# A decoder layer on one core: the softmax shifts reach q's stack by a ScalarE copy instead of a transfer, and the scores lead by two units instead of three

## The chip, the cores and the metric

One core of one Trainium2 chip runs the kernel. The metric is the device time of one execution in microseconds (us); the kernel before takes 220.78 us (median of 3 runs, 220.52 to 220.98). Its work runs on TensorE (PE in the profile; PEld is its weight load), VectorE (DVE), ScalarE (ACT), GpSimd (POOL) and the queue of SyncE (SP), which only issues transfers. Each engine takes its instructions in the order written and waits on semaphores that others raise.

## The reference

A decoder layer on x of 4 batches, 256 tokens and 256 columns:

```
x = layernorm(x + attention(x))        # 32 heads of 8, sliding window of 128
x = layernorm(x + routed(x))           # 4 experts, chosen by the token's id, up, silu, down with ctx
x = layernorm(x + int8_linear(x))      # rows of x and of the weight rounded to 8 bits
```

The attention is what matters here. With blocks of 128 queries, each block sees its own keys up to the query itself and the keys of the block before within the window:

```
scores = einsum('bhnrd,bhncd->bhnrc', qb, kw) / sqrt(8)
scores = where(valid, scores, finfo.min)
out    = einsum('bhnrc,bhncd->bhnrd', softmax(scores), vw)
```

The softmax subtracts each query's largest score. That value, with its sign turned, is called the shift below.

## The kernel before, in words

**Stacks.** q and k are computed in f32 and written as three bf16 parts each. The parts lie one below the other in `qs` and `ks`, 72 rows (`STACK`) for one head, so that one bf16 matmul over 72 rows gives a score of nearly f32 precision. A stack holds 16 heads of one batch; there are 8 stacks and 3 slots (`SLOTS`). They are filled by transfers through DRAM (`spread`), which the SP queue issues (L315 to L329, and the loop from L355).

**Units.** A unit is 4 heads of one batch, `NU` = 32 in all, and the main loop does one unit a step. Four things happen to a unit:

1. Scores, on PE: `scores_both` (two heads at a time, L906, into bank `s_both`) and `scores_own` (four heads, L923, into bank `s_own`), both with the triangular mask added by a matmul of `identb` and `tri`. DVE takes the largest of each row (`max_both`, `max_own`, L609), three reductions a unit.
2. The shift: POOL splits it into two bf16 halves (`split`, L427), PE turns the 128x8 block by two matmuls with the identity (`turn_shift`, L942), the result goes to rows that belong to q's stack.
3. `logits` (L960): the scores again, transposed (keys on partitions), with the shift added by extra rows of the stacks; ACT takes the exponential (L497) of all three banks `lg` in one instruction.
4. `weigh` (L980): the probabilities times the values, on PE, summed for two units in columns 0 to 255 of bank `obank`. After every second unit ACT copies them out (`copy_out`, L500), PE turns them (`turn_out`, L1003, into columns 256 to 511 of the same bank), and DVE divides by the sums (`normalise`, L626).

`lg` exists once, so the logits of a unit wait for the exponential of the unit before.

**The shift's way before.** The turned shift lands in 8 rows of `s_both`, beside the scores. DVE copies it to `shift_rows` (L624), and ACT's queue issues a transfer of 4 KB that puts the two rows of each head below q's 72 (L484), where two rows of ones in `ks` meet them. So the logits take 74 rows. `scores_both` of a later unit waits for the DVE copy (L913), since it writes the same bank.

**The order in a step.** The order is written out by hand. With `LEAD` = 3, step u does on PE: `scores_both` (first half) and `scores_own` of unit u + 3, in odd steps `turn_out`, `logits` of u, `turn_shift` of u + 2, `scores_both` (second half) of u + 3, `weigh` of u - 1, and then what is due of the later stages: projections, expert matmuls (L1068, L1081, L1101, L1112) and the int8 linear. Three units are scored ahead of the loop, with the value products (L863) for tiles 3 to 7 between them. The logits' third bank is done first in the first 14 steps, in matmuls 64 columns wide, and last after that, in matmuls 32 wide.

**ACT's order** in step u is: exponential of u, in even steps `copy_out`, the transfer of unit u + 2's shift, then copies and activations of the later stages. **DVE's** is: the first maximum of u + 3, in odd steps `normalise`, the other maxima with later stages' work between, and the shift's copy at the end. **SP** waits in its loop for the shift's copy of unit u (L358) and then issues what belongs to u.

Of the kernel before, what the change touches and what calls it, by code (L numbers as in the profile page):

```python
# [17 lines left out]
F32 = mybir.dt.float32  # L18
# [6 lines left out]
P = 128  # L25
# [3 lines left out]
W = 128  # L29
# [31 lines left out]
SHIFT = STACK  # L61
DEEP = SHIFT + 2

LEAD = 3
# [16 lines left out]
def decoder_layer(nc, xT, x, tok, wqT, wkT, wvT, woT, ctxT, ffw, ffb, out):  # L81
    with ExitStack() as ctx:  # L82
# [18 lines left out]
        onesb = sb("onesb", [P, 2 * SLOTS * HT * T // P], BF16)  # L101
# [11 lines left out]
        shift_rows = sb("shift_rows", [2 * UH, 4, T], BF16)  # L113
# [41 lines left out]
        v_banks = [obank[:, :], ca[:, :], cb[:, :]]  # L155
        shiftT = s_both[0:2 * UH, 2 * WIN:2 * WIN + T // 2].bitcast(BF16)
        turned = obank[:, T:2 * T]

# [9 lines left out]
        onesb_made = sem("onesb_made")  # L168
# [22 lines left out]
        shift_stacked = [sem(f"shift_stacked{i}") for i in range(4)]  # L191
# [113 lines left out]

        part_made = [part1_made, part2_made, part3_made]
# [8 lines left out]
        def stack(eng, st, t):  # L315
# [3 lines left out]
            eng.wait_ge(parts_out[t][m][b], 16 * NPART)  # L319
            if st >= SLOTS:  # L320
                eng.wait_ge(logits_done, US * (st - SLOTS + 1))
# [10 lines left out]
        def _(sp):  # L332
# [5 lines left out]
            sp.wait_ge(onesb_made, 1)  # L338
            sp.dma_start(ks[SHIFT:SHIFT + 2, :, :, :].rearrange("p a h n -> p (a h n)"), onesb[:, :]).then_inc(rows_stacked, 16)
# [52 lines left out]
        def _(pool):  # L392
            pool.memset(ident[:, :], 0.0).then_inc(zeroed, 1)
            pool.memset(onesb[:, :], 1.0).then_inc(onesb_made, 1)
            pool.wait_ge(zeroed, 1)
# [6 lines left out]
            pool.wait_ge(zeroed, 2)  # L402
            for n, sign in ((0, 1), (1, -1)):
                pool.affine_select(out=tri[:, n, :], in_=tri[:, n, :], pattern=[[sign, P]], compare_op=ALU.is_ge,
                                   fill=NEG, base=0, channel_multiplier=-sign).then_inc(tri_made, 1)
            for at in (0, AT_ODD):
# [5 lines left out]
            for i, value in enumerate((ROUND, -ROUND)):  # L412
                pool.memset(rounding[:, i:i + 1], value).then_inc(rounding_made, 1)
            pool.wait_ge(consts_made, 2)

# [42 lines left out]
        def _(act):  # L458
# [27 lines left out]
            for t in range(NT):  # L486
                if t == 6:
                    stack_shift(0)
                act.wait_ge(v_done, t + 1)
                v = v_banks[t % 3][:, 0:D].rearrange("p (h two d) -> p h two d", two=2, d=DK)  # L490
# [754 lines left out]
```

## Time and profile before

| what | value |
|---|---|
| median of 3 runs | 220.78 us |
| the profiled execution's own time | 221.2 us |
| its span | 219.4 us |
| PE busy | 191.8 us, 87% |
| DVE busy | 139.2 us, 63% |
| ACT busy | 85.9 us, 39% |
| POOL busy | 60.8 us, 28% |
| mean granted clock of TensorE | 0.955 of full speed |

The span is the time from the first to the last instruction of the profiled execution; its own time has 1.8 us around that. Busy shares are means over stages that differ: projections until about 21 us, scores ahead of the loop until 33 us, the 32 steps until about 170 us, and the tail of the last batch, in which a chain of matmuls and norms runs to the end.

### The profile page before, as it was taken

The page shows a single profiled execution, that of the slowest core. Times are in us where ns is not written, and L with a number is a line of the kernel's source. Part 1 is how long each engine was busy: PE and PEld are TensorE (multiplying, and loading weights), DVE is VectorE, ACT ScalarE, POOL GpSimd, SP SyncE. Part 2 cuts the span into 40 slices and gives each one's busy share as a digit, 9 for nine tenths or more (in the row PEclk, how much of TensorE's full clock was granted, in tenths as well). Part 3 has the DMA queues.
Part 4 walks back from the last instruction along what each step waited for, and adds up shares of the span by engine and source line. Part 5 has one row for each costly group of instructions (what it writes and reads, how often), then busy time and mean ns, then how long its engine had stood idle before and what let it go on. Part 6 is the DMA issues. An engine that isn't in the chain of part 4 may idle for free. (4 is left out here: it accounts for less than half of the span.)

```text
span 219.4 us, 8328 instructions
## 1 busy us (share of the span) xinstructions
PE 191.8 (87%) x3546; PEld 141.5 (64%) x3546; DVE 139.2 (63%) x339; ACT 85.9 (39%) x114; POOL 60.8 (28%) x120
## 2 busy tenths in 40 slices
PE   7999787989989969899999979999997977999730
PEld 3445555857757647788787847778875754888610
DVE  3377445488677674834675398478737249677864
ACT  2467122345555433534723454366335430103030
POOL 8000001021231130600350055036205207556331
PEclk9999997699999996999999999999999999999965
DMA  6736363753345345364352331000010000100101
GB/s 180 247 105 191 103 185 113 215 193 109 111 99 158 110 126 157 114 167 106 114 144 55 96 104 23 4 4 5 4 52 3 1 0 3 48 0 0 45 4 48
DMA packets 14966, 19.45 MB, mean 89 GB/s; under 512 B 1746, under 2 KB 13138, under 8 KB 13778
## 3 DMA queue, kind: packets, MB, share of 16 engines
q1 hardware_dynamic: 12978, 17.75, 28.0%
q10 hardware_dynamic: 1952, 1.18, 1.7%
q8 instruction: 28, 0.46, 0.9%
q14 instruction: 8, 0.07, 0.1%
HBM read 14.55 MB, written 4.19 MB: 85 GB/s over the span
## 5 line engine op out<-in xcount | busy, mean ns | idle before, releaser
L497 ACT ACTIVATE probs<-lg 128x1536 f32<-128x1536 f32 x32 | 46.4, 1451 | 65.6 <-PE lg L887 65.6
L609 DVE TENSOR_REDUCE negmax<-s_both 128x2 f32<-128x320 f32 x64 | 31.3, 490 | 43.8 <-PE s_both L887 40.1
L434 POOL CAST shift<-negmax 128x8 bf16<-128x8 f32 x32 | 13.8, 431 | 111.3 <-DVE negmax L609 111.3
L916 PE MATMUL s_both<-ks,qs 72*32 72x160 bf16 x512 | 23.7, 243 | 9.3 <-DVE shift_rows L624 5.6
L894 PE MATMUL lg<-qs,ks 74*32 74x160 bf16 (+6 forms) x912 | 28.1, 223 | 0.4 <-DMA qs<-shift_rows 0.4
L887 PE MATMUL lg<-tri,identb 128*32 128x128 bf16 (+1 forms) x356 | 23.9, 228 | 0.6 <-issue 0.6
L894 PEld LDWEIGHTS lg<-qs,ks 74*32 74x32 bf16 (+1 forms) x912 | 20.4, 99 | 5.5 <-issue 3.3
L916 PEld LDWEIGHTS s_both<-ks,qs 72*32 72x32 bf16 x512 | 11.4, 96 | 19.2 <-issue 11.7
L995 PE MATMUL obank<-probs,v_aug 128*32 128x256 f32 x256 | 22.3, 398 | 0.0
L609 DVE TENSOR_REDUCE negmax<-s_own 128x4 f32<-128x512 f32 x32 | 21.9, 683 | 0.6 <-PE s_own L887 0.5
L419 POOL TENSOR_TENSOR rstd<-veps,half 128x2 f32<-128x2 f32 (+1 forms) x14 | 9.5, 676 | 35.2 <-DVE veps L679 35.2
L887 PE MATMUL s_both<-tri,identb 128*32 128x128 bf16 x256 | 17.9, 228 | 0.0
L1081 PE MATMUL cb<-ctx_sb,am 128*128 128x256 f32 x64 | 15.2, 386 | 0.0
L1068 PE MATMUL cb<-xm,ctx_sb 128*128 128x256 f32 x64 | 15.1, 384 | 0.0
L998 PE MATMUL obank<-probs,v_aug 128*32 128x128 f32 x256 | 14.9, 282 | 0.0
L887 PEld LDWEIGHTS lg<-tri,identb 128*32 128x32 bf16 (+1 forms) x356 | 14.1, 98 | 0.8 <-issue 0.8
L894 PE MATMUL s_own<-ks,qs 72*32 72x96 bf16 (+5 forms) x376 | 13.7, 207 | 0.0
L998 PEld LDWEIGHTS obank<-probs,v_aug 128*32 128x32 f32 x256 | 11.4, 113 | 3.3 <-issue 0.2
L1081 PEld LDWEIGHTS cb<-ctx_sb,am 128*128 128x128 f32 x64 | 11.7, 190 | 2.1 <-issue 0.8
L1068 PEld LDWEIGHTS cb<-xm,ctx_sb 128*128 128x128 f32 x64 | 11.7, 190 | 1.9 <-issue 0.6
L887 PE MATMUL s_own<-tri,identb 128*32 128x128 bf16 (+1 forms) x94 | 12.2, 246 | 0.0
L633 DVE RECIPROCAL rden<-obank 128x16 f32<-128x16 f32 x16 | 4.1, 256 | 12.4 <-PE obank L1009 11.7
(145 smaller groups left out, 356.9 us busy)
## 6 DMA issues: line engine op xcount, KB each, us to landing
qs<-spread SPq DMA_DIRECT2D x24, 192.0 KB
ks<-spread SPq DMA_DIRECT2D x24, 192.0 KB
spread<-parts SPq DMA_DIRECT2D x48, 64.0 KB, 2.9
ctx_sb<-ctxT SPq DMA_DIRECT2D x4, 256.0 KB, 4.2
x_sb<-x SPq DMA_DIRECT2D x4, 256.0 KB, 4.0
y_out<-res SPq DMA_DIRECT2D x3, 256.0 KB, 2.1
xT_sb<-xT SPq DMA_DIRECT2D x2, 256.0 KB, 3.5
xT_sb<-xT SPq DMA_DIRECT2D x1, 512.0 KB, 6.4
```

Of the source, the lines that this page charges most:

```text
L419: pool.tensor_tensor(rstd[:, k, tiles], veps[:, k, tiles], half[:, tiles], ALU.pow).then_inc(rstd_made, 1)
L434: pool.tensor_copy(hi, nm).then_inc(high_made, 1)
L497: nc.scalar.activation(probs[:, u % 3, :], lg[:, :, :].rearrange("p a b -> p (a b)"), ACT.Exp, scale=SCALE).then_inc(probs_made, 1)
L609: dve.tensor_reduce(dst, scores, AX.X, ALU.max, negate=True).then_inc(max_taken, 1)
L633: dve.reciprocal(rden[:, :].rearrange("p (n h) -> p n h", n=NB), tr[:, :, :, DK]).then_inc(den_inv, 1)
L887: mm = pe.matmul(place(g), identb[:, g * wide:(g + 1) * wide], moving, start=False, stop=True, skip_group_check=True)
L894: pe.matmul(place[g * wide:(g + 1) * wide, cols], stationary[:, g * wide:(g + 1) * wide], moving[:, cols], start=first, stop=False, skip_g ...
L916: pe.matmul(s_both[g * Q4:(g + 1) * Q4, n * WIN:(n + 1) * WIN], q[:, 2 * half_of_heads + n, W + g * Q4:W + (g + 1) * Q4], k[:, 2 * half_of ...
L995: pe.matmul(obank[n * Q4:(n + 1) * Q4, 0:T], values(n, 0), probs[:, u % 3, n * T:(n + 1) * T], start=(behind == 0), stop=False, skip_group ...
L998: mm = pe.matmul(obank[n * Q4:(n + 1) * Q4, W:T], values(n, 1), probs[:, u % 3, UH * T + n * W:UH * T + (n + 1) * W], start=False, stop=Tr ...
L1068: mm = pe.matmul(UP_OUT[d][:, f * T:(f + 1) * T], ctx_sb[:, e, c, f * P:(f + 1) * P], xm[:, e, c, :], start=(c == 0 and e == 0), stop=(c = ...
L1081: mm = pe.matmul(DOWN_OUT[d][:, i * D:(i + 1) * D], am[:, e, f, i * P:(i + 1) * P], ctx_sb[:, e, f, :], start=(f == 0 and e == 0), stop=(f ...
```

## The change

ScalarE now takes the turned shift itself. `turn_shift` writes it to rows 96 to 103 of `obank`, columns 256 to 511, in f32 (an ordinary matmul with the identity instead of a transpose in bf16). ACT copies those 8 rows into rows 96 to 103 of q's stack, once for each of the unit's 4 heads, which is 8 partitions of 1024 elements (`copy_shift`). The 8 rows hold both halves of all four heads. In `ks` the rows 96 to 103 hold zeros and ones (`picked`, `pick`, `pickb`), so that each head picks its own two. The logits take 104 rows; the rows between 72 and 95 are cleared once. The DVE copy, `shift_rows` and the 32 transfers are gone.

`LEAD` becomes 2. Two units are scored ahead of the loop; the value products of tiles 5 to 7 move into steps 0 to 2. `turn_shift` of unit u + 1 moves into `logits` of step u: after the third bank in the first 14 steps, after the first bank later.

The new semaphore waits: `turn_shift` waits for `copy_out` and `normalise` of earlier units, since all three use `obank`, and `weigh` waits for the ACT copy of the shift that was turned in the same step. `scores_both` no longer waits for a copy of the shift. ACT's copy of unit u + 1's shift stands ahead of the exponential of u.

The core of the diff:

```diff
-SHIFT = STACK
-DEEP = SHIFT + 2
-LEAD = 3
+SHIFT = 96
+SHIFTS = 2 * UH
+DEEP = SHIFT + SHIFTS
+LEAD = 2
...
-        shiftT = s_both[0:2 * UH, 2 * WIN:2 * WIN + T // 2].bitcast(BF16)
+        shiftT = obank[SHIFT:SHIFT + SHIFTS, T:2 * T]
...
-            def stack_shift(u):
+            def copy_shift(u):
                 _, i, heads, _ = unit(u)
-                act.wait_ge(shift_copied, u + 1)
-                act.dma_start(qs[SHIFT:SHIFT + 2, i, heads, :], shift_rows[:, u % 4, :]).then_inc(shift_stacked[u % 4], 16)
+                act.wait_ge(shift_turned, u + 1)
+                nc.scalar.copy(qs[SHIFT:DEEP, i, heads, :], shiftT.rearrange("p (o n) -> p o n", o=1)
+                               .broadcast_to([SHIFTS, UH, T])).then_inc(shift_copied, 1)
...
             for u in range(ALL_STEPS):
+                if u + LEAD - 1 < NU:
+                    copy_shift(u + LEAD - 1)
                 if u < NU:
                     exponentials(u)
...
-            def copy_shift(u):
-                dve.wait_ge(shift_turned, u + 1)
...
-                dve.tensor_copy(shift_rows[:, u % 4, :], shiftT).then_inc(shift_copied, 1)
...
             def scores_both(u, half_of_heads):
...
-                if u >= 2:
-                    pe.wait_ge(shift_copied, u - 1)
...
             def turn_shift(u):
                 pe.wait_ge(shift_split, u + 1)
-                pe.wait_ge(max_taken, min(3 * NU, 3 * (u + 1) + 1))
-                if u >= 1:
+                step = u - LEAD + 1
+                if u == 0:
+                    pe.wait_ge(v_copied, 2)
+                else:
                     pe.wait_ge(shift_copied, u)
+                if step >= 3:
+                    pe.wait_ge(o_copied, (step - 1) // 2)
+                    pe.wait_ge(o_normed, (step - 1) // 2)
...
             def logits(u):
...
-                pe.wait_ge(shift_stacked[u % 4], 16 * (u // 4 + 1))
+                pe.wait_ge(shift_copied, u + 1)
...
                 if wide == Q2:
                     third_bank(q, k, wide)
+                    if u + LEAD - 1 < NU:
+                        turn_shift(u + LEAD - 1)
...
+                    if wide == Q4 and c == 0 and u + LEAD - 1 < NU:
+                        turn_shift(u + LEAD - 1)
...
             def weigh(u):
...
                 pe.wait_ge(probs_made, u + 1)
+                pe.wait_ge(shift_copied, min(u + 1 + LEAD, NU))
```

On PE the end of an odd step (step 5) stood so before. `lg` are the logits' banks, `s_both` takes the turned shift (L949) and the scores (L916), and L995 is the first matmul of `weigh`:

```order
L887 MATMUL lg<-tri,identb 64x4x64 x2
L894 MATMUL lg<-qs,ks 32x160 x8
L887 MATMUL lg<-tri,identb 32x4x32 x4
L894 MATMUL lg<-qs,ks 32x160 x8
L887 MATMUL lg<-tri,identb 32x4x32 x4
L949 MATMUL s_both<-identb,shift 8x128 [waits shift_copied,max_taken,shift_split]
L949 MATMUL s_both<-identb,shift 8x128
L916 MATMUL s_both<-ks,qs 32x160 [waits shift_copied,max_taken]
L916 MATMUL s_both<-ks,qs 32x160 x7
L887 MATMUL s_both<-tri,identb 32x2x2x32 x4
L995 MATMUL obank<-probs,v_aug 32x256 [waits o_normed,o_copied,probs_made]
```

The same place in the changed kernel, where L986 turns the shift (into `obank`), L945 are the scores and L1038 begins `weigh`:

```order
L918 MATMUL lg<-tri,identb 64x4x64 x2
L986 MATMUL obank<-identb,shift 8x128 [waits o_copied,o_normed,shift_copied,shift_split]
L986 MATMUL obank<-identb,shift 8x128
L925 MATMUL lg<-qs,ks 32x160 x8
L918 MATMUL lg<-tri,identb 32x4x32 x4
L925 MATMUL lg<-qs,ks 32x160 x8
L918 MATMUL lg<-tri,identb 32x4x32 x4
L945 MATMUL s_both<-ks,qs 32x160 [waits max_taken]
L945 MATMUL s_both<-ks,qs 32x160 x7
L918 MATMUL s_both<-tri,identb 32x2x2x32 x4
L1038 MATMUL obank<-probs,v_aug 32x256 [waits o_copied,o_normed,shift_copied,probs_made]
```

The two turning matmuls moved ahead of two banks of the logits and wait for `o_normed`; `weigh` waits for `shift_copied`.

On ACT the order around steps 3 and 4 was this before (L484 issues the shift's transfer, L497 is the exponential, L504 `copy_out`):

```order
L497 ACTIVATE probs<-lg 128x1536 [waits pv_done,logits_done]
L484 DMA qs<-shift_rows 2x4x256 [waits shift_copied]
L497 ACTIVATE probs<-lg 128x1536 [waits pv_done,logits_done]
L504 COPY o_sb<-obank 128x256 [waits o_turned,pv_done]
L484 DMA qs<-shift_rows 2x4x256 [waits shift_copied]
```

And in the changed kernel (L513 is the copy of the shift, L531 the exponential):

```order
L513 CAST qs<-obank 8x4x256 [waits shift_turned]
L531 ACTIVATE probs<-lg 128x1536 [waits pv_done,logits_done]
L513 CAST qs<-obank 8x4x256 [waits shift_turned]
L531 ACTIVATE probs<-lg 128x1536 [waits pv_done,logits_done]
L538 COPY o_sb<-obank 128x256 [waits o_turned,pv_done]
```

The transfer behind the exponential became a copy ahead of it.

## Rows read from the trace of the kernel before

**Rows 1.** Stretches: length, busy of PE, PEld, DVE, ACT, POOL; clock; DMA.

```profile
32.00:36.00 4.00, 2.58 (x83) 1.71 (x82) 1.93 (x5) 0.88 (x3) 0.39 (x2) 0.98 0.35 88
36.00:42.00 6.00, 5.30 (x109) 4.49 (x111) 2.78 (x7) 2.48 (x2) 0.79 (x4) 0.50 0.62 196
44.00:56.00 12.00, 10.80 (x300) 7.52 (x292) 9.16 (x27) 6.34 (x8) 2.03 (x8) 1.00 0.45 144
```

**Rows 2.** Waits of PE, 45 to 168 us: total us, times, longest.

```profile
PE s_both L916 <- DVE shift_rows L624: 3.6, 7, 1.3
PE s_both L916 <- DMA ks<-spread: 2.1, 2, 1.3
```

**Rows 3.** ACT by line and form: count, busy us, mean ns, idle before.

```profile
L504 ACT COPY o_sb<-obank 128x256 f32<-128x256 f32 x16 | 5.9, 366 | 1.6 <-PE obank L998 1.6
L474 ACT CAST parts<-obank 128x512 bf16<-128x512 f32 x2 | 1.2, 586 | 1.7 <-PE obank L853 1.7
```

**Rows 4.** Timeline of PE, step 20 (even): start us, us, what.

```profile
114.18 0.32 PE L916 MATMUL s_both<-ks,qs 72*32 72x160 bf16 x8
114.55 0.23 PE L894 MATMUL lg<-qs,ks 74*32 74x160 bf16 x1
...
114.75 0.24 PE L894 MATMUL lg<-qs,ks 74*32 74x160 bf16 x2
...
115.17 0.23 PE L887 MATMUL lg<-tri,identb 128*32 128x128 bf16 x2
115.23 0.27 PE L949 MATMUL s_both<-identb,shift 128*8 128x128 bf16 x2
115.33 0.32 PE L916 MATMUL s_both<-ks,qs 72*32 72x160 bf16 x8
...
115.54 0.60 PE L995 MATMUL obank<-probs,v_aug 128*32 128x256 f32 x8
```

**Rows 5.** Timeline of ACT: the exponentials of steps 0, 3, 6 and 20, a copy_out.

```profile
35.57 1.45 ACT L497 ACTIVATE probs<-lg 128x1536 f32<-128x1536 f32 x1 [2.98 <-PE lg L887]
...
47.47 1.45 ACT L497 ACTIVATE probs<-lg 128x1536 f32<-128x1536 f32 x1 [2.41 <-PE lg L887]
...
57.12 1.45 ACT L497 ACTIVATE probs<-lg 128x1536 f32<-128x1536 f32 x1 [0.93 <-PE lg L887]
...
115.45 1.45 ACT L497 ACTIVATE probs<-lg 128x1536 f32<-128x1536 f32 x1 [3.00 <-PE lg L887]
...
166.79 0.37 ACT L504 COPY o_sb<-obank 128x256 f32<-128x256 f32 x1
```

**Rows 6.** Timeline of PE: turn_out behind that copy.

```profile
167.21 0.44 PE L1009 MATMUL obank<-ident,o_sb 128*128 128x128 f32 x2 [1.18 <-ACT o_sb L504]
```

**Rows 7.** Timeline of PE, step 4, one of the first 14.

```profile
49.17 0.39 PE L894 MATMUL lg<-qs,ks 74*64 74x128 bf16 x8
...
49.60 0.32 PE L894 MATMUL lg<-qs,ks 74*32 74x160 bf16 x8
...
50.38 0.62 PE L995 MATMUL obank<-probs,v_aug 128*32 128x256 f32 x8
```

**Rows 8.** Timeline of PE, step 21 (odd).

```profile
119.24 0.44 PE L1009 MATMUL obank<-ident,o_sb 128*128 128x128 f32 x2
119.61 0.32 PE L894 MATMUL lg<-qs,ks 74*32 74x160 bf16 x8
...
119.82 0.31 PE L894 MATMUL lg<-qs,ks 74*32 74x160 bf16 x8
```

**Rows 9.** Timeline of DVE, step 21: the end of normalise.

```profile
120.01 0.29 DVE L636 TENSOR_TENSOR o_tok<-obank,rden 128x128 f32<-128x128 f32 x1
```

**Rows 10.** Timeline of PE ahead of the loop: a value product, units 1 and 2.

```profile
24.99 1.13 PE L863 MATMUL ca<-wv_sb,xT_sb 128*128 128x256 f32 x4
26.05 0.32 PE L916 MATMUL s_both<-ks,qs 72*32 72x160 bf16 x8
...
29.75 0.32 PE L916 MATMUL s_both<-ks,qs 72*32 72x160 bf16 x8
```

More of the change, by code:

```diff
@@ L154, in decoder_layer @@
         proj_banks = [s_both[:, :], obank[:, :], ca[:, :], cb[:, :]]
[L155 to L156 removed]
+        v_banks = [(obank, ca, cb)[t] if t < 3 else (ca, cb)[(t - 3) % 2] for t in range(NT)]
         turned = obank[:, T:2 * T]
+        shiftT = obank[SHIFT:SHIFT + SHIFTS, T:2 * T]
         in_xT = [sem(f"in_xT{i}") for i in range(KC + 1)]
@@ L337, in _ @@
             sp.dma_start(xT_sb[:, :, PAIR:N], xT_v[:, :, PAIR:N]).then_inc(in_xT[KC], 16)
-            sp.wait_ge(onesb_made, 1)
-            sp.dma_start(ks[SHIFT:SHIFT + 2, :, :, :].rearrange("p a h n -> p (a h n)"), onesb[:, :]).then_inc(rows_stacked, 16)
+            sp.wait_ge(pickb_made, 1)
+            for i in range(SLOTS):
+                sp.dma_start(ks[SHIFT:DEEP, i, :, :].rearrange("p h n -> p (h n)"), pickb[:, :]).then_inc(rows_stacked, 16)
             for n, r in ((0, 0), (1, 0), (0, 1), (0, 2), (1, 1), (1, 2)):
@@ L405, in _ @@
                                    fill=NEG, base=0, channel_multiplier=-sign).then_inc(tri_made, 1)
+            pool.wait_ge(tri_made, 2)
+            pool.memset(between(qs, 0), 0.0).then_inc(cleared, 1)
+            pool.wait_ge(cleared, 1)
             for at in (0, AT_ODD):
@@ L413, in _ @@
                 pool.memset(rounding[:, i:i + 1], value).then_inc(rounding_made, 1)
+            pool.wait_ge(rounding_made, 2)
+            pool.wait_ge(v_padded, 4)
             pool.wait_ge(consts_made, 2)
+            for i in range(1, SLOTS):
+                pool.memset(between(qs, i), 0.0).then_inc(cleared, 1)
+                pool.memset(between(ks, i), 0.0).then_inc(cleared, 1)
+            pool.wait_ge(cleared, 2 * SLOTS - 1)
             def rsqrt(k, tiles, n):
@@ L944, in turn_shift @@
                 pe.wait_ge(shift_split, u + 1)
-                pe.wait_ge(max_taken, min(3 * NU, 3 * (u + 1) + 1))
-                if u >= 1:
+                step = u - LEAD + 1
+                if u == 0:
+                    pe.wait_ge(v_copied, 2)
+                else:
                     pe.wait_ge(shift_copied, u)
+                if step >= 3:
+                    pe.wait_ge(o_copied, (step - 1) // 2)
+                    pe.wait_ge(o_normed, (step - 1) // 2)
+                within = step >= 2 and step % DU == 0
                 for n in range(NB):
-                    mm = pe.transpose(shiftT[:, n * W:(n + 1) * W], shift[:, u % 2, n, :, :].rearrange("p a h -> p (a h)"), identb[:, :])
+                    mm = pe.matmul(shiftT[:, n * W:(n + 1) * W], shift[:, u % 2, n, :, :].rearrange("p a h -> p (a h)"), identb[:, :],
+                                   start=not within and n == 0, stop=True, skip_group_check=True)
                 mm.then_inc(shift_turned, 1)
@@ L1173, in _ @@
                     logits(u)
-                if ahead - 1 < NU:
-                    turn_shift(ahead - 1)
                 if ahead < NU:
```

72 lines of the change are left out of this document (45 added, 27 removed).

## The prediction

> **What bounds the kernel now.** I read the busy shares by stage first, then PE's waits, then the timelines of single steps. The reader is to see that PE sets the pace of the 32 steps. Even between 44 and 56 us, where the later stages have not begun, it is busy for 10.80 of 12 us, against 9.16 on DVE and 6.34 on ACT [rows 1]. In step 20 one group of matmuls follows the other without a gap [rows 4]. PE's list of waits from 45 to 168 us shows what the change can give back there: 3.6 us for DVE's copy of the shift (7 times) and 2.1 us for k's stack (2 times) [rows 2]. The transfer that brings the shift to q's stack is not in that list at all: with three units of lead it lands in time. So a wait that is added on PE counts in full, except where it lies in one of those gaps.
>
> **The new wait ahead of weigh.** In a step the changed kernel turns the shift of unit u + 1, ACT copies it, and `weigh` may start only behind that copy. Everything of the later stages stands behind `weigh` on PE's queue, so they wait too.
>
> The copy is 1024 elements on each of 8 partitions, which no row shows. ACT takes 366 ns for 256 f32 elements and 586 for 512 [rows 3], and 1.45 us for the exponential of 1536 [rows 5]. Between 512 and 1536 that is 0.84 ns an element, so 0.586 + 512 x 0.00084 = 1.02 us. All these rows have 128 partitions; I assume that 8 are no faster. The bounds: 0.37 us, if the four repeats cost nothing, and 1.45 us.
>
> The chain runs so. The pair of turning matmuls takes 0.27 us from its start [rows 4]. ACT starts about 0.05 us behind PE: the last masks of step 20 end at 115.17 + 0.23 = 115.40 and the exponential starts at 115.45 [rows 4, 5]. The copy takes 1.02. PE starts behind ACT after 0.05 us in one row (166.79 + 0.37, then 167.21) [rows 5, 6]; I take 0.10, since `weigh` first loads weights. In all 0.27 + 0.05 + 1.02 + 0.10 = 1.44 us from the first turning matmul to `weigh`.
>
> What PE has to do meanwhile: in the later steps the turning pair, the second bank, the third bank and the second half of the scores. Those are the same instructions that stood from 114.75 to 115.54, 0.79 us [rows 4]. In the first 14 steps it is the pair, two banks and the scores, 49.60 to 50.38, 0.78 us [rows 7]. So PE stands for 1.44 - 0.79 = 0.65 us (0.66 early) in every step. Steps 3 to 13 give 11 x 0.66 = 7.3, steps 14 to 30 give 17 x 0.65 = 11.0 (in step 31 nothing is left to turn): **18.3 us**. Steps 1 and 2 fall under the lead below. The exponential of u, queued on ACT behind the copy, starts later by the same amount as `weigh`, and the next logits need it only about 1.5 us after that, when `weigh` and the next scores are done. So I add nothing for it.
>
> **The new wait for normalise.** In odd steps `turn_out`, `normalise` and `turn_shift` use one bank, in this order. In step 21 `turn_out` starts at 119.24 and DVE ends `normalise` at 120.01 + 0.29 = 120.30 [rows 8, 9], 1.06 us later, and 1.16 with 0.10 for PE to start. Unhindered, PE would come to the turning pair after `turn_out` (0.37, to 119.61) and one bank (0.21, to 119.82) [rows 8]: 0.58 us early. In the first 14 steps the third bank stands ahead of it, 0.43 us (49.17 to 49.60) [rows 7], which leaves 0.36. Odd steps 3 to 13: 6 x 0.36 = 2.2. Odd steps 15 to 29: 8 x 0.58 = 4.6. Together **6.8 us**. The copy then starts later too, so this comes on top of the 18.3.
>
> **What goes.** Both waits of [rows 2], **5.7 us**: `scores_both` has no copy to wait for, and the next maximum, which is now late next, is long done when PE stands ahead of `weigh`. k's stack is asked for at the same step as before but needed one step later. SP now waits for a copy one step later for the rest of its list, which moves some issues of weights and parts by a step; each has several steps to land. DVE loses 32 copies, which it needs nowhere.
>
> **The lead.** One unit fewer ahead of the loop: units 1 to 2 took 26.05 to 29.75, 3.70 us, of which two value products of 1.06 (24.99 to 26.05) [rows 10] come later all the same. 1.6 us are left. Its scores come back in step 29, which had none: 114.18 to 114.55 and 115.33 to 115.54, 0.6 us [rows 4]. Then there is the stretch at the lower clock: the granted clock is 0.50 from 36 to 42 us, which is 1.2 of 2.4 GHz, after 32 to 36 with PE busy for 2.58 of 4 us [rows 1]. Steps 0 to 2 took 47.47 - 35.57 = 11.90 us, the next three 57.12 - 47.47 = 9.65 [rows 5]. I take it that the 2.25 us do not come back, since value products now fill steps 0 to 2: **3.85 - 0.6 = 3.25 us** gained. The setup ahead (clearing rows, rows of k, three more transfers) stands beside the projections on POOL, DVE and SP, and I count nothing.
>
> **The sum.** 18.3 + 6.8 - 5.7 - 3.25 = +16.2 us on the profiled execution's 221.2, so 237.4. The median lies 0.4 lower, and I take **237 us**. With the copy at its upper bound the 28 steps cost 0.43 more each, 249; at the lower bound see the first rival.
>
> **Rivals.** *The copy hides, and the kernel is faster.* If ACT needs 0.37 us, the chain is 0.79 and PE never stands ahead of `weigh`. Then 6.8 - 5.7 - 3.25 = -2.2, or 218.6. It decides below about 0.45 us for the copy, where 28 x 0.08 eats the gain. For it: four repeats of one row. Against it: each form of ACT in the rows pays by element.
>
> *The first steps swallow the waits.* If between steps 3 and 13 another chain than PE's sets the pace (maxima, exponentials), then 7.3 + 2.2 = 9.5 us of waiting cost nothing, and the time is about 227. Against it: PE busy 10.80 of 12 us there [rows 1].
>
> *The clock falls.* More standing on PE may bring back the lower clock in the early steps. Each such stretch costs 2.25 us, as above; with the one that I dropped and three more in steps 3 to 13 it is + 9, or 246. For it: the drop came after a stretch in which PE stood for 1.4 of 4 us [rows 1], and an early odd step will stand for 0.66 + 0.36 = 1.0 us of about 4.2. Against it: the even steps stand less, and from step 15 on long expert matmuls fill the steps. The Trainium skill, page "TensorE: Matmul & The Clock Gate", section "Why this matters for your kernels", asks only that no long idle gaps lie between bursts of matmuls; by that rule waits of 0.65 us leave the clock up and 237 stands. The trace does not quite agree: the clock fell although PE was busy for 2.58 of the 4 us ahead [rows 1].
>
> **How the numbers follow.** Forecast 0.68, between 231 and 243 by itself; clock 0.15; swallowed 0.10; hidden 0.05; a sum near nothing 0.02. A difference of 0.2% is about what a measurement of this kernel can tell from no change. That gives faster 0.06, the same 0.02, slower 0.92. The range takes in the swallowed and the clock's case: 226 to 247 us.
>
> **What would show it.** A row for the copy with about 1.02 us and ACT busy by some 32 us more. PE waiting at the first matmul of `weigh` for the ACT copy, about 30 times and 0.5 to 0.7 us each. PE waiting at the turning pair for `normalise` in odd steps, 14 times. No wait of `scores_both` for the shift or for k's stack. The granted clock near full from 36 to 42 us. I am wrong if the copy is much shorter than 1 us, if `weigh` does not wait, or if the steps from 14 on do not grow by 0.65 (even) and 1.2 us (odd).

## The result and the profile after

The changed kernel took **245.63 us** (median of 240.66, 243.82, 247.44 and 250.05) beside 220.88 us for the kernel before on the same chip. The ratio is **1.0946**, 95% interval 1.0781 to 1.1112. In a second group it took 242.97 us beside 220.79, a ratio of 1.0989 (1.0889 to 1.1088). The forecast was 237 us in a range of 226 to 247. Direction and the two new waits came as forecast; the size is 9 us short by the first median and 6 by the second.

Executions of the same kernel spread with TensorE's granted clock, and the ratios leave the slowest of them out, which is why they lie below the ratio of the medians. So two profiles are read here: the first, an execution of 250.05 us at a mean clock of 0.944, and that of the repeat, 239.69 us at 0.981, which is better to compare step by step.

The costliest groups of the first profile that the forecast spoke of (line, engine, operation, out<-in with shapes and count, then busy us and mean ns of one, then idle time just ahead of them and what ended it):

```profile
L513 ACT CAST qs<-obank 8x1024 bf16<-8x1024 f32 x32 | 32.2, 1005 | 63.6 <-PE obank L986 63.6
L1038 PE MATMUL obank<-probs,v_aug 128*32 128x256 f32 x256 | 21.1, 395 | 17.3 <-ACT qs L513 9.7
L945 PE MATMUL s_both<-ks,qs 72*32 72x160 bf16 x512 | 24.0, 243 | 4.7 <-DMA ks<-spread 3.2
L986 PE MATMUL obank<-identb,shift 128*8 128x128 bf16 x64 | 8.9, 222 | 6.1 <-DVE o_tok L670 6.1
```

The copy (L513) takes 1.005 us, against 1.02 worked out from [rows 3, 5]. Ahead of `weigh` (L1038) PE stood for 17.3 us, at the turning pair (L986), waiting for `normalise`, for 6.1. And there is a row that the forecast did not have: 3.2 us in a single wait of the first scores (L945) for k's stack (1.42 in the kernel before).

PE's waits in the repeat, 45 to 190 us (waiting line, what it waited for, total us, times, longest), answer [rows 2]:

```profile
PE obank L1038 <- ACT qs L513: 8.0, 12, 0.8
PE obank L1038 <- issue: 7.7, 14, 0.6
PE obank L986 <- DVE o_tok L670: 6.1, 13, 1.3
PE obank L1052 <- ACT o_sb L538: 1.2, 3, 0.8
```

Both rows of [rows 2] are gone. The second row names no releaser, but it stands at the same instruction and in the odd steps; there too the copy has just ended, as the next lines show. PE in steps 20 and 21 of the repeat answers [rows 4, 8] (start us, us, what; idle time ahead in brackets):

```profile
122.90 0.22 PE L986 MATMUL obank<-identb,shift 128*8 128x128 bf16 x1
...
123.43 0.22 PE L918 MATMUL s_both<-tri,identb 128*32 128x128 bf16 x2
...
124.36 0.64 PE L1038 MATMUL obank<-probs,v_aug 128*32 128x256 f32 x8 [0.63 <-ACT qs L513]
...
128.10 0.44 PE L1052 MATMUL obank<-ident,o_sb 128*128 128x128 f32 x2
...
129.30 0.22 PE L986 MATMUL obank<-identb,shift 128*8 128x128 bf16 x1 [0.46 <-DVE o_tok L670]
...
130.71 0.64 PE L1038 MATMUL obank<-probs,v_aug 128*32 128x256 f32 x8 [0.55 <-issue]
```

And ACT over the same time:

```profile
123.21 1.00 ACT L513 CAST qs<-obank 8x1024 bf16<-8x1024 f32 x1 [2.78 <-PE obank L986]
...
129.61 1.00 ACT L513 CAST qs<-obank 8x1024 bf16<-8x1024 f32 x1 [3.65 <-PE obank L986]
```

From the first turning matmul to `weigh` it is 124.36 - 122.90 = 1.46 us (1.44 forecast), of which the profile shows PE standing for 0.63. In step 21 the copy ends at 130.61 and `weigh` starts at 130.71.

The clock is the other thing to read. The stretch from 24 to 38 us, and one around 150 us, first in the profile of 250.05 us (length, busy of PE, PEld, DVE, ACT, POOL, granted clock, DMA share, GB/s):

```profile
24.00:38.00 14.00, 10.30 (x131) 6.45 (x135) 4.53 (x8) 2.08 (x6) 0.79 (x4) 0.56 0.47 144
146.00:156.00 10.00, 8.21 (x126) 5.46 (x128) 5.54 (x16) 3.55 (x4) 4.80 (x7) 0.66 0.15 48
```

and then the stretch from 24 to 38 us in the repeat:

```profile
24.00:38.00 14.00, 11.68 (x254) 7.85 (x254) 6.50 (x12) 7.27 (x12) 1.58 (x8) 1.00 0.40 121
```

In the first, TensorE ran at 1.2 of 2.4 GHz from 26 to 39 us and again from 149 to 155; in the repeat at no time before the tail. The first scores on PE and the starts of exponentials 4 and 31 on ACT, of the first profile:

```profile
26.42 0.46 PE L945 MATMUL s_both<-ks,qs 72*32 72x160 bf16 x8 [3.23 <-DMA ks<-spread]
...
55.48 1.45 ACT L531 ACTIVATE probs<-lg 128x1536 f32<-128x1536 f32 x1
...
197.30 1.45 ACT L531 ACTIVATE probs<-lg 128x1536 f32<-128x1536 f32 x1 [1.33 <-PE lg L918]
```

and of the repeat:

```profile
24.20 0.32 PE L945 MATMUL s_both<-ks,qs 72*32 72x160 bf16 x8 [1.87 <-DMA ks<-spread]
...
48.76 1.45 ACT L531 ACTIVATE probs<-lg 128x1536 f32<-128x1536 f32 x1
...
186.96 1.45 ACT L531 ACTIVATE probs<-lg 128x1536 f32<-128x1536 f32 x1 [1.33 <-PE lg L918]
```

The same three of the kernel before, in the profile of the forecast:

```profile
22.85 0.32 PE L916 MATMUL s_both<-ks,qs 72*32 72x160 bf16 x8 [1.42 <-DMA ks<-spread]
...
50.23 1.45 ACT L497 ACTIVATE probs<-lg 128x1536 f32<-128x1536 f32 x1 [1.31 <-PE lg L887]
...
168.49 1.45 ACT L497 ACTIVATE probs<-lg 128x1536 f32<-128x1536 f32 x1 [1.33 <-PE lg L887]
```

With these the time can be laid out by stage. All in us, against the profile of the forecast; the forecast's 3.85 of gain less 1.02 of waits in step 3 stand in the second line, the rest of its sum in the third:

| stage | forecast | repeat, 239.69 | first profile, 250.05 |
|---|---|---|---|
| up to the first scores | 0 | +1.35 | +3.57 |
| first scores to exponential 4 (before: 27.38) | -2.83 | -2.82 | +1.68 |
| exponential 4 to 31 (before: 118.26) | +19.0 | +19.94 | +23.56 |
| exponential 31 to the end (before: 50.9) | 0 | 0 | 0 |
| in all | +16.2 | +18.5 | +28.8 |

### The profile page after: what moved, and what is told of

Its sections match the earlier page's. It is cut to its first block and busy times, and to the rows that moved or that the text cites. A ratio compares the mean times of both kernels' runs of the same rounds, so it can differ in the third digit from the quotient of the medians.

```text
span 248.2 us, 8309 instructions
## 1 busy us (share of the span) xinstructions
PE 200.5 (81%) x3556; PEld 142.4 (57%) x3556; DVE 136.9 (55%) x310; ACT 118.2 (48%) x146; POOL 67.0 (27%) x126
## 5 line engine op out<-in xcount | busy, mean ns | idle before, releaser
L513 ACT CAST qs<-obank 8x1024 bf16<-8x1024 f32 x32 | 32.2, 1005 | 63.6 <-PE obank L986 63.6
L531 ACT ACTIVATE probs<-lg 128x1536 f32<-128x1536 f32 x32 | 46.5, 1452 | 2.1 <-PE lg L918 1.3
L463 POOL CAST shift<-negmax 128x8 bf16<-128x8 f32 x32 | 10.2, 320 | 136.1 <-DVE negmax L649 136.1
L1038 PE MATMUL obank<-probs,v_aug 128*32 128x256 f32 x256 | 21.1, 395 | 17.3 <-ACT qs L513 9.7
L925 PE MATMUL lg<-qs,ks 104*32 104x160 bf16 (+6 forms) x912 | 31.0, 223 | 1.0 <-issue 1.0
L945 PE MATMUL s_both<-ks,qs 72*32 72x160 bf16 x512 | 24.0, 243 | 4.7 <-DMA ks<-spread 3.2
L918 PE MATMUL lg<-tri,identb 128*32 128x128 bf16 (+1 forms) x356 | 26.1, 228 | 0.0
L925 PEld LDWEIGHTS lg<-qs,ks 104*32 104x32 bf16 (+1 forms) x912 | 22.7, 98 | 4.6 <-issue 4.6
L945 PEld LDWEIGHTS s_both<-ks,qs 72*32 72x32 bf16 x512 | 12.5, 97 | 13.6 <-issue 11.1
L918 PE MATMUL s_both<-tri,identb 128*32 128x128 bf16 x256 | 18.4, 230 | 1.2 <-issue 1.2
L1038 PEld LDWEIGHTS obank<-probs,v_aug 128*32 128x32 f32 x256 | 6.1, 108 | 22.6 <-issue 22.4
L448 POOL TENSOR_TENSOR rstd<-veps,half 128x2 f32<-128x2 f32 (+1 forms) x14 | 9.5, 676 | 32.2 <-DVE veps L713 32.2
L1111 PE MATMUL cb<-xm,ctx_sb 128*128 128x256 f32 x64 | 17.3, 425 | 0.0
L918 PEld LDWEIGHTS lg<-tri,identb 128*32 128x32 bf16 (+1 forms) x356 | 17.1, 98 | 0.0
L1124 PE MATMUL cb<-ctx_sb,am 128*128 128x256 f32 x64 | 15.2, 386 | 0.0
L986 PE MATMUL obank<-identb,shift 128*8 128x128 bf16 x64 | 8.9, 222 | 6.1 <-DVE o_tok L670 6.1
L925 PE MATMUL s_own<-ks,qs 72*64 72x128 bf16 (+5 forms) x384 | 13.6, 207 | 0.0
```

Source lines behind the costliest of these rows:

```text
L448: pool.tensor_tensor(rstd[:, k, tiles], veps[:, k, tiles], half[:, tiles], ALU.pow).then_inc(rstd_made, 1)
L463: pool.tensor_copy(hi, nm).then_inc(high_made, 1)
L513: nc.scalar.copy(qs[SHIFT:DEEP, i, heads, :], shiftT.rearrange("p (o n) -> p o n", o=1) .broadcast_to([SHIFTS, UH, T])).then_inc(shift_cop ...
L531: nc.scalar.activation(probs[:, u % 3, :], lg[:, :, :].rearrange("p a b -> p (a b)"), ACT.Exp, scale=SCALE).then_inc(probs_made, 1)
L918: mm = pe.matmul(place(g), identb[:, g * wide:(g + 1) * wide], moving, start=False, stop=True, skip_group_check=True)
L925: pe.matmul(place[g * wide:(g + 1) * wide, cols], stationary[:, g * wide:(g + 1) * wide], moving[:, cols], start=first, stop=False, skip_g ...
```

## The experiments

### The changed kernel again (e1_after_again)

No edit. Expected:

> The changed kernel once more, unaltered, as the footing for the three beside it. The four executions so far took 240.66, 243.82, 247.44 and 250.05 us at mean clocks of 0.980, 0.966, 0.947 and 0.944. Theory A (the spread is the clock of TensorE alone): time times the missing half of the clock lines up, so an execution at a clock near 0.98 takes 240 to 241 us and has no half-clock stretch in the steps, one at 0.945 takes 247 to 250. Theory B (the spread is transfers that land at other times): executions of one clock differ by several us, and the waits for DMA differ between profiles.

Measured: 239.69, 243.58, 242.36 and 244.52 us at clocks of 0.981, 0.966, 0.976 and 0.953. With the first four there are eight executions, and the time rises as the clock falls, from 239.69 at 0.981 to 250.05 at 0.944; a straight line leaves 1.0 us of scatter. Theory A holds to about that. The repeat's profile has no half-clock stretch in the steps.

### The transfers of k's rows behind the first stack (e2_rows_late)

```
-            sp.wait_ge(pickb_made, 1)
-            for i in range(SLOTS):
-                sp.dma_start(ks[SHIFT:DEEP, i, ...], pickb[:, :])
             for n, r in ((0, 0), (1, 0), ...):
                 write_part(sp, n, r, 0)
             stack(sp, 0, 0)
             stack(sp, 0, 1)
+            (the same three lines; PE waits for them ahead of logits(0))
```

> Only the three transfers of k's picking rows move: they are issued behind the first stack of q and k, and are waited for at the first logits. Theory A (they hold up the weights and the first parts): the projections no longer wait 1.5 us for wq, the first scores come at about 22.9 us as in the kernel before and not at 26.4, PE's wait ahead of them falls from 3.2 to about 1.4 us, and the time falls by 3.5 us, and by up to 3 us more where the lower clock that followed that wait does not come. Theory B (the clearing of rows on POOL and DVE is what is late): first scores stay at about 26.4 us and the time within 1 us of the changed kernel.

Measured: 245.60 us (242.10 to 245.67) beside 242.97. The first scores:

```profile
25.16 0.32 PE L944 MATMUL s_both<-ks,qs 72*32 72x160 bf16 x8 [3.18 <-DMA ks<-spread]
```

Neither theory is met. The first stack still comes late. The projections no longer wait for weights, but in the unaltered repeat they do not either, so that wait is not shown to come from the three transfers. In this place the three stand on the queue right behind the stack's own, which are still under way; a later place is tried further below.

### turn_out first in the odd steps (e3_out_first)

```
                 ahead = u + LEAD
+                if 3 <= u < STEPS and u % DU == 1:
+                    turn_out((u - 3) // DU)
                 if ahead < NU:
                     stacked(ahead)
...
-                if 3 <= u < STEPS and u % DU == 1:
-                    turn_out((u - 3) // DU)
                 if u < NU:
                     logits(u)
```

On DVE `normalise` goes ahead of the first maximum likewise.

> Only turn_out moves, to the start of the odd steps, ahead of the first half of the scores and of scores_own, and normalise goes ahead of the first maximum on DVE. Theory A (14 waits of the turning pair for normalise add to the copy's): the 6.1 us at the turning pair fall below 1 us and the time falls by 5 to 7 us. Theory B (the copy out of obank on ACT, which stands behind the exponential, is then late for turn_out, or DVE's maxima come late): PE waits at turn_out or at the scores instead, and the time falls by less than 2 us.

Measured: 240.33 us (237.45 to 243.06) beside 242.97. PE's waits from 45 to 190 us:

```profile
PE obank L1038 <- ACT qs L513: 9.6, 15, 0.8
PE obank L1038 <- issue: 7.7, 14, 0.6
PE obank L1052 <- ACT o_sb L538: 5.8, 9, 0.8
PE obank L986 <- DVE o_tok L670: 0.5, 1, 0.5
```

The wait for `normalise` is gone (6.4 in the whole repeat, 0.5 here), the waits ahead of `weigh` stay, and `turn_out` waits for the copy out instead (5.8). Exponential 4 to 31 took 187.15 - 53.71 = 133.44 us, 4.8 less than the 138.20 of the repeat, and only 0.4 of it before exponential 14 (41.36 against 41.80). From 14 on it is 4.3 us, close to the 4.6 counted there, though PE's standing fell by only 2.5 of them (by the stretches shown further below) and its busy time by the rest. In the first 14 steps another wait is right behind, `turn_out`'s for the copy out, 3.2 us there, which is theory B. The median, 2.6 us less, lies between the theories.

### Half of the copy (e4_half_copy)

```
-   nc.scalar.copy(qs[SHIFT:DEEP, i, heads, :], shiftT ... .broadcast_to([SHIFTS, UH, T]))
+   two = slice(heads.start, heads.start + 2 * DU, DU)
+   nc.scalar.copy(qs[SHIFT:DEEP, i, two, :], shiftT ... .broadcast_to([SHIFTS, 2, T]))
```

> ACT copies the shifts to two of the four heads only (512 elements on each of 8 partitions in place of 1024); the other two heads' rows stay cleared, and the exponential has a smaller factor, so that shift is left out of the computation for half of the heads. Theory A (the copy's length is on PE's path in full): the copy takes 0.58 us in place of 1.005, PE's waits ahead of weigh shrink from about 0.6 to 0.2 us, 17.3 to about 5.5 us in all, and the time falls by 28 x 0.42 = 12 us. Theory B (weigh would wait for something else next, such as the turning pair's split on POOL, or the copy costs the same however short): less than 4 us.

The edit shown is the copy; this kernel leaves the shift of half the heads out of its result. Measured: 233.10 us (228.97 to 234.81) beside 242.97, 9.9 less. The copy in this run, by line and shape:

```profile
L514 ACT CAST qs<-obank 8x512 bf16<-8x512 f32 x32 | 18.5, 578 | 63.8 <-PE obank L987 63.7
```

and what PE waited for from 45 to 190 us:

```profile
PE obank L1039 <- ACT qs L514: 2.9, 12, 0.4
PE s_both L946 <- DVE negmax L650: 1.3, 3, 0.6
```

The waits ahead of `weigh` fell from 16.9 to 3.2 us over the whole run, more than the 12 that were expected, and the time by less. From exponential 4 to 31 they fell by 12.3 us (15.2 to 2.9), and PE's whole standing by 8.5 (23.8 to 15.3); the rest came back as waits in other places, 1.3 us of it for maxima. Theory A holds in kind: the time fell by four fifths of the 12 us expected.

### Turning pair and copy behind weigh (e5_behind2, e6_behind3)

```
                 if 1 <= u <= NU:
                     weigh(u - 1)
+                if u + LEAD - 1 < NU:
+                    turn_shift(u + LEAD - 1)
...
(ACT)
-                if u + LEAD - 1 < NU:
-                    copy_shift(u + LEAD - 1)
                 if u < NU:
                     exponentials(u)
+                if u + LEAD - 1 < NU:
+                    copy_shift(u + LEAD - 1)
                 if 2 <= u < STEPS and u % DU == 0:
                     copy_out(u // DU - 1)
```

`turn_out` goes behind the third bank (first 14 units) or the first group of the logits (later). The second kernel has `LEAD = 3` besides. Expected of two units of lead:

> The turning pair of the changed kernel goes behind weigh, ACT's copy behind the exponential and ahead of the copy out, and turn_out behind the first group of the logits; even steps turn into rows 64 to 71 of the bank and odd steps into rows 96 to 103. Scores still lead by two units. Theory A (only the place of copy and turning pair makes PE stand, not the copy's length): weigh no longer waits for ACT (16.9 us at the unaltered kernel in its last profile) and the turning pair no longer for normalise (6.4 us); the copy is needed at the next logits, behind exponential 1.45 + copy 1.0 = 2.45 us after the last logits, against PE's 2.3 us in the first steps and 3 to 5 us later; so the time is 240 to 244 less about 20, 219 to 225. Theory B (ACT's queue becomes the bound, since copy, exponential and copy out now stand in a row ahead of the next logits and turn_out): PE waits at logits or turn_out instead, and the time is above 230.

and of three:

> The same with scores that lead by three units, as in the kernel before, so that a shift's copy has a whole step more. Theory A (with turning pair and copy behind weigh, the lead decides whether logits wait in the first 14 steps): against two units of lead the waits of logits for the copy vanish, 1 to 4 us, against 1.6 us more ahead of the loop; 217 to 225 us, and as the waits of the kernel before for the shift's copy on DVE (3.6) and k's stack (2.1) are gone, within 4 us of the kernel before. Theory B (the lead does not matter where the copy stands behind the exponential): the same as with two units but 1 to 2 us longer.

Measured: 229.07 us (227.79 to 232.85), ratio to the kernel before 1.0267 (1.0165 to 1.0369); and 225.00 us (221.37 to 232.67), ratio 1.0149 (1.0018 to 1.0281). PE's waits from 45 to 190 us with two units:

```profile
PE lg L925 <- ACT qs L513: 7.4, 10, 1.9
```

and over the whole run with three:

```profile
PE obank L1050 <- ACT o_sb L540: 4.5, 8, 1.0
```

The copy is as long as before, and 14 and 18 us of the 242.97 are gone: it was the place of copy and turning pair that made PE stand. With two units the logits wait for it (7.4), which lies between the two theories. With three no instruction of PE waits for the copy itself, which is theory A; `turn_out` waits 4.5 us for the copy out, which stands behind it on ACT. Why `weigh` has to wait for a copy of other columns at all no run here shows. The Trainium skill, page "PSUM — Partial Sum Buffer", section "PSUM bank collisions raise a hardware error", says that two engines may not be in one bank and quadrant of PSUM together, whatever the addresses, so a semaphore has to part them; `weigh` writes the rows and the bank that ACT reads.

### Matmuls ahead of the first scores (e7_fill)

```
             for t in range(3):
                 values_of(t)
+            for _ in range(8):
+                pe.matmul(s_both[:, :], warm[:, 0:P], warm[:, :], start=True, stop=True)
```

> The changed kernel with 8 more matmuls on cleared data (128x512 each, as those at the very start, which took 0.45 us each) on PE between the first three value products and the first scores, where it stood for 1.9 to 3.7 us. Theory A (it is this standing that lowers the clock at 25 us): the stretch at half the clock between 25 and 40 us, which three of the four profiles taken with the wait of 3 us or more show and the one with 1.9 us does not, does not come; exponential 4 starts near 48.8 us as in the profile without a stretch, and the times lie at 239 to 243 instead of 240 to 250. Theory B (the clock falls for another reason, so for the thin work of the first steps): the stretch comes all the same, at 30 to 40 us, and the times do not change.

Measured: 243.63 us (241.16 to 249.30), executions at clocks from 0.948 to 0.975. The profile, of 241.16 us, shows the eight and what was left of the wait:

```profile
21.28 1.89 PE L1191 MATMUL s_both<-warm 128*128 128x512 bf16 x8
24.37 0.32 PE L946 MATMUL s_both<-ks,qs 72*32 72x160 bf16 x8 [1.20 <-DMA ks<-spread]
```

It has no stretch at half the clock before 40 us, which theory A asked for, but one at 141 to 146 us, and the times are those of the changed kernel, which theory B asked for. Other profiles without the eight, with waits of 1.9 and 2.6 us, have no such stretch either, so the run does not show that the eight matmuls kept it away. As to the time it decides nothing.

### The transfers later still (e8_rows_later)

As in the second run, with the three lines behind the six transfers of the second stack's parts.

> The three transfers of k's picking rows once more later: behind the six transfers of the parts of the second stack, so that no stack is under way on that queue. Theory A (the transfers of the first stack were slowed by the three beside them, ahead of them or behind): PE's wait ahead of the first scores falls to about 1.4 us as in the kernel before, the first scores come at 22.9 to 23.5 us instead of 24.2 to 26.4, the projections wait no longer for weights, and the time falls by 1.5 to 6 us. Theory B (the first stack comes late for another reason, such as the clearing of rows that it waits for): the first scores stay at 24 us or later and the time does not change.

Measured: 241.57 us (239.91 to 243.99), ratio 1.0831 (1.0654 to 1.1007). SP's queue in the first 24 us of this run:

```profile
8.39 5.08 SPq L321 DMA_DIRECT2D spread<-parts  x6
13.58 2.18 SPq L341 DMA_DIRECT2D qs<-spread  x3
...
20.78 2.02 SPq L361 DMA_DIRECT2D ks<-pickb  x3
```

in the repeat of the changed kernel:

```profile
5.31 2.14 SPq L354 DMA_DIRECT2D ks<-pickb  x3
8.38 5.08 SPq L321 DMA_DIRECT2D spread<-parts  x6
14.14 2.14 SPq L341 DMA_DIRECT2D qs<-spread  x3
```

and in its first profile:

```profile
7.50 6.80 SPq L321 DMA_DIRECT2D spread<-parts  x6
16.29 2.13 SPq L341 DMA_DIRECT2D qs<-spread  x3
```

The parts are issued no earlier with the three out of the way (8.39 us against 8.38 in the repeat). What changes is that the first stack, which waits for the parts to land, is then issued 0.1 us behind the last part, where it had come 0.7 us behind it in the repeat (13.46 to 14.14) and 2.0 in the first profile (14.30 to 16.29). The first scores come:

```profile
23.68 0.32 PE L944 MATMUL s_both<-ks,qs 72*32 72x160 bf16 x8 [1.33 <-DMA ks<-spread]
```

PE stands there for as long as in the kernel before (1.42): theory A for the start. Exponential 4, at 48.25 us, still has the 0.5 us that the first scores gained on the repeat; then PE stands once for 1.3 us in the logits of step 5, with no releaser in the profile, and exponential 5, at 53.64, is 0.6 us later than in the repeat (53.07). The median is 1.4 us below 242.97, no more than single executions scatter, so that the gain reaches the end is not shown.

### The kernel before again (e9_before_again)

No edit.

> The kernel before once more, unaltered, for a profile at another clock. Its executions beside the other runs spread from 218.3 to 226.0 us at mean clocks from 0.982 to 0.945. Theory A (the stretches at half the clock at 36 to 43 and 83 to 88 us of its first profile come and go as in the changed kernel): a profile near 0.98 has neither, exponential 4 starts at about 47 instead of 50.2 us and the stretch from exponential 4 to 31 takes about 116.5 instead of 118.3 us. Theory B (the stretch at 36 us belongs to the kernel's order of work): it is there again.

Measured: 223.69 us (221.68 to 226.16). The profile, of 221.68 us, had its first scores at 23.87, after a wait of 1.59 us, and the clock was full in the stretch that the forecast had spoken of [rows 1]:

```profile
34.00:38.00 4.00, 2.80 (x102) 2.24 (x102) 2.36 (x6) 1.45 (x1) 0.78 (x4) 1.00 0.32 91
38.00:42.00 4.00, 2.56 (x86) 1.84 (x80) 2.57 (x6) 1.45 (x1) 0.39 (x2) 1.00 0.61 200
```

So theory A is right that stretches come and go in the kernel before too, and wrong in their price: exponential 4 was at 49.94 and not at 47. From the first scores to it 26.07 us went by, against 27.38 with the stretch: 1.3 us. At the full clock PE was busy for 5.4 of these 8 us, so part of what a faster TensorE saves there is standing, and one wait of it has a name. Up to 60 us the logits stood for the shift's transfer (total us, times, longest), where the profile with the stretch has 0.4 us:

```profile
PE lg L894 <- DMA qs<-shift_rows: 1.6, 2, 1.5
```

The transfer does not always land in time, as the prediction had it from its one profile; at the full clock it cost 1.5 us in step 2. The changed kernel has no such transfer. Exponential 4 to 31 took 117.86 us, against 118.26 with the stretch at 83 to 88 us.

### Both corrections, and a last attempt (e10_behind3_later, e11_ends, e12_start_mended)

Three units of lead with turning pair and copy behind `weigh`, and the transfers behind the second stack's parts:

> The order of the run with three units of lead and the turning pair behind weigh, with the three transfers of k's picking rows behind the parts of the second stack. Theory A (the two changes are worth what each was worth alone): first scores at 23.5 to 23.7 instead of 24.9 us, 1.2 us less, so 220 to 223 us, level with the kernel before within 1%. Theory B (the transfers then collide with the second stack, whose scores come right after): k's or q's second stack comes late in the first steps and the time stays at 222 to 226.

Measured: 222.47 us (221.50 to 224.50), ratio 1.0115 (1.0041 to 1.0189), first scores at 23.38 us. Theory A for the time; against the kernel before it is just over the 1%. This is the best order found for the new path of the shift, and it is still not faster than the kernel before.

```
+        def at_end(u):
+            return u >= 14 and u % DU == 0
...
(PE, last in the step; ACT likewise, as its last work of the step)
+                if u + LEAD - 1 < NU and at_end(u):
+                    pe.wait_ge(o_copied, u // DU)
+                    turn_shift(u + LEAD - 1)
```

> The last order with three units of lead, but in even steps from 14 on the turning pair goes to the end of the step, behind the copy out and the later stages' work, and ACT's copy of the shift behind all its other work of the step. Theory A (turn_out waits 4.3 us in all for a copy out that stands behind the shift's copy on ACT): the waits of turn_out in the later steps, about 2 us, go, and the time falls by 1 to 3 us, to 219.5 to 221.5, level with the kernel before. Theory B (turn_out then waits for the shift's copy itself, 1.0 us, which now starts late): the time does not change or grows by 1 to 3 us.

Measured: 226.65 us (223.56 to 229.66), ratio 1.0260 (1.0143 to 1.0377): theory B, and worse. `turn_out` waits 6.6 us in place of 4.3, and the turning pair 2.6 besides for the copy out.

> The changed kernel's order of steps with the three transfers behind the parts of the second stack and the 8 matmuls on cleared data ahead of the first scores. Theory A (of what the changed kernel lost beyond the waits in the steps, the late first stack and the lower clock behind it are the rest): first scores at 23.4 to 23.7 us, PE standing for under 1.3 us ahead of them, no stretch at half the clock before 40 us, and a median 1 to 3 us below the 243.0 of the changed kernel beside it. Theory B (the executions' spread comes from stretches that may lie anywhere): the profile shows the better start, the median stays within 1 us of 243.

Measured: 242.04 us (239.36 to 245.65), ratio 1.0986 (1.0858 to 1.1114). First scores at 23.28 us, no lower clock before 40 us, but one at 53 to 57 us, behind a stand of 1.7 us at `turn_out` without a releaser. The median is 0.9 us below 242.97: theory B. The late start and its clock are not where most of the missing time lies.

## Why the forecast was right and where it was short

**The copy and its wait: right.** 1.005 us against 1.02; ACT busy for 118.2 us against 85.9, of which the copies are 32.2; 28 waits at `weigh`, 16.9 us in the repeat against 18.3. Half a copy took 9.9 us off the time, and another place of the whole copy and the turning pair 14 to 18.

**The wait for normalise: right in number and size.** 14 waits, 6.4 us against 6.8. Moving `turn_out` gave 4.8 us, nearly all in the later steps.

**What goes: right in kind.** No wait for DVE's copy of the shift is left, and none for k's stack behind the first. The 5.7 us are again those of one execution: from 45 to 168 us the kernel before again had 4.2 us (9 times) for DVE's copy and none for k's stack.

**The steps as a whole: near, and in part by luck.** Exponential 4 to 31 grew by 19.9 us (against the kernel before again, 20.3), 19.0 forecast. Cut at exponential 14, the profile of the forecast has (length, busy of PE first):

```profile
50.23:88.10 37.87, 33.86 (x920) 25.11 (x922) 26.44 (x67) 17.97 (x19) 7.99 (x21) 0.95 0.44 124
88.10:168.49 80.39, 76.21 (x1869) 60.43 (x1872) 51.07 (x134) 37.01 (x39) 24.80 (x46) 1.00 0.25 68
```

the repeat:

```profile
48.76:90.56 41.80, 33.79 (x911) 24.11 (x912) 24.53 (x57) 27.80 (x30) 6.74 (x21) 1.00 0.40 115
90.56:186.96 96.40, 80.57 (x1905) 60.91 (x1908) 49.03 (x120) 53.26 (x56) 24.37 (x48) 1.00 0.21 59
```

and the run with `turn_out` first, from 14 on:

```profile
95.07:187.15 92.08, 78.76 (x1902) 60.99 (x1906) 48.35 (x120) 53.25 (x55) 24.38 (x48) 1.00 0.21 60
```

In the repeat PE stands 15.6 us more than before and is busy for 4.3 us more. The sum had 18.4 us of standing (the two new waits less what goes, without step 3) and 0.6 of work. So two errors of about 3 us lie against each other. One reason shows in step 20: `weigh` starts 0.06 us behind the start of the last masks in the kernel before (115.48, 115.54) and 0.93 behind it in the repeat (123.43, 124.36), 0.87 later, of which the list of waits counts 0.63. The work that the forecast set against the copy, 0.79 us, is thus 0.59 there (1.46 less 0.87). Where PE does not stand, groups of matmuls overlap; the overlap that a stand takes away shows as busy time and not as standing. That this makes up all of the 4.3 us is not shown.

**The lead: this step failed, in two terms.** The first is its last sentence, that the setup ahead costs nothing. In the eight profiles with the three transfers of k's rows ahead of the parts or behind the first stack the first scores came at 24.2 to 26.4 us, against 22.9 and 23.9 in the two of the kernel before and 23.3 to 23.7 in the four with the transfers out of the way. That is 0.3 to 3.6 us more (1.4 from the middle of the eight, 24.7, to the mean of the two). With the three ahead of the parts the first stack is issued 0.7 to 2.0 us behind the last part, in the other runs and in the kernel before about 0.1 or less. In the first profile PE waited 1.5 us for weights besides:

```profile
10.03 1.98 PE L883 MATMUL ca<-xT_sb,wq_sb 128*128 128x512 f32 x4 [1.49 <-DMA wq_sb<-wqT]
```

No other profile with the transfers ahead has this wait, so it is not shown to be theirs. The forecast looked for the cover of POOL, DVE and SP, which had room (the parts are issued as early as without the three); the landing of the parts had none.

The second is the 2.25 us for the lower clock from 36 to 42 us. It was read from one execution as if it belonged to the kernel. The repeat of the kernel before had no such stretch, and from the first scores to exponential 4 it was 1.3 us faster for it, the wait for the shift's transfer included. That the second line of the table comes out at -2.82 beside -2.83 is luck of the pair, a profile before with a stretch there and a repeat without one: against the kernel before again the repeat gains 26.07 - 24.56 = 1.5 us there, and the first profile, with a stretch, loses 1.7 in that line. In the changed kernel a longer stretch came where PE stood longest ahead of the first scores. The eleven profiles of the changed kernel and its variants that show such a wait, by its length:

| wait, us | 3.74 | 3.23 | 3.18 | 2.96 | 2.63 | 2.60 | 1.87 | 1.34 | 1.33 | 1.26 | 1.20 |
|---|---|---|---|---|---|---|---|---|---|---|---|
| granted clock, 24 to 38 us | 0.55 | 0.56 | 0.63 | 0.63 | 1.00 | 1.00 | 1.00 | 1.00 | 1.00 | 1.00 | 1.00 |

From the first scores to exponential 4 it is 29.06 us in the first profile and 24.56 in the repeat, so the lower clock cost 4.5 us there. The repeat's steps, with waits of 0.6 us, stayed at the full clock. The Trainium skill's rule that the prediction cites (page "TensorE: Matmul & The Clock Gate", section "Why this matters for your kernels": no long idle gaps between bursts of matmuls) agrees with these rows. The stretches inside the steps (53 to 57 us in one profile, 141 to 146 and 148 to 156 in others) have no gap as long ahead of them; what brings them stays open.

**The rivals.** The copy did not hide. The first steps swallowed little or nothing: exponential 4 to 14 grew by 3.9 us (5.2 against the kernel before again), where the sum has 5.2 (8.4 of new waits in steps 4 to 13, less 3.2 of [rows 2] that lie there). The rival of the falling clock named 246 us, close to the median of 245.63, but for other reasons: it put the stretches in steps 3 to 13, the profile of 250.05 us has them ahead of step 0 and around 150 us, and with none at all in the steps the repeat was 18.5 us slower. That the number came near was luck.

**What stays open.** Each kernel's time follows its clock. Lines through the eight executions of the changed kernel and 46 of the kernel before give 240.5 and 218.8 us at a clock of 0.98, and 247.1 and 224.8 at 0.95: about 22 us at equal clock. The pair of profiles gives 18.5 because it is not at equal clock. At the repeat's 0.981 the lines have 240.3 and 218.6 us: the repeat lies 0.6 below its line, and the 221.2 us that the forecast started from, taken at 0.955, 2.6 above that of the kernel before. With 2.25 us of clock that should not have been counted, about 1.4 of start and 1 in the steps, 16.2 becomes 20.9. The last microsecond is not accounted for. Single executions scatter by 1.0 and 1.4 us about the lines, and the pair of profiles nearest in clock, the repeat and the kernel before again (0.981 and 0.974), differs by 18.0 only.

## What to carry to other kernels

Before a wait is put between two pieces of work on the busiest engine, lay out the chain turn, copy, start in the order of the program and set it against what that engine has to do meanwhile: here 1.44 us against 0.79, while half a step later and with three units of lead no instruction of PE waited for the same copy. A list of waits counts less than such a stand costs (0.63 of 0.87 us in step 20), as the lost overlap stands in the busy time. A setup counted at nothing needs a cover on each resource that it uses, the transfers among them. And a stretch at the lower clock in one profile is a property of that execution until a second one shows it.

## What the runs showed of the hardware

An ACT copy of PSUM to bf16 on 8 partitions takes what one on 128 takes: 578 ns for 512 elements, against 586 for the 128-partition copy in [rows 3], and 1005 for 1024.

Eight matmuls of 128x512 in bf16 took 3.60 us at the very start of the program and 1.89 us at 21 us, both at a granted clock of 1.00 in the profile; the expectation of the run with the eight had taken the first price for both.
